# Gelu as tanh and GpSimd products, inverse deviation as a GpSimd power, in a vision transformer block

### What is the reference?

```python
def _gelu(x):
    return jax.nn.gelu(x, approximate=True)
def _layernorm(x, axis=-1, eps=1e-05):
    m = jnp.mean(x, axis=axis, keepdims=True)
    v = jnp.var(x, axis=axis, keepdims=True)
    return (x - m) / jnp.sqrt(v + eps)
...
    attn = jnp.einsum('bhle,bhse->bhls', Q, K) / scale
    topv, top_idx = jax.lax.top_k(attn, 26)
    sm = jax.nn.softmax(topv, axis=-1)
    attn_w = jnp.zeros_like(attn).at[bi, hi, li, top_idx].set(sm)
    out = jnp.einsum('bhls,bhse->bhle', attn_w, V)
...
    affinity = jax.nn.softmax(jnp.einsum('bsd,de->bse', x, gate_weight), axis=-1).transpose(0, 2, 1)
    gating, index = jax.lax.top_k(affinity, 24)
    x_in = jnp.take_along_axis(x[:, None, :, :], index[..., None], axis=2)
    h = jax.nn.gelu(jnp.einsum('bekd,edh->bekh', x_in, w1) + b1[None, :, None, :])
    x_e = jnp.einsum('bekh,ehd->bekd', h, w2) + b2[None, :, None, :]
    # weighted by gating and added back at the tokens' rows
```

### Which lines change?

ScalarE's Gelu becomes a copy and a square out of PSUM, and a tanh. GpSimd makes the cubic argument between them and the final product after them, each as a tensor_scalar and a tensor_tensor over one half (128x384). Layer norm's first estimate of the inverse deviation, an Ln and an Exp on ScalarE, becomes a power on GpSimd, ahead of the same Newton step. One table set is loaded at the start and none later.

```diff
-    EXP_LN_TABLES = "natural_log_exp_and_others"
+    EXP_TANH_TABLES = "exp_and_others"
...
             def refine(mvt, r, step, used, done, n):
                 var = mvt[:, :, 1]
-                pool.wait_ge(exped, 2 * n + 2)
+                pool.wait_ge(step, 2 * R * n + 2 * R)
+                pool.wait_ge(used, past(R * n))
+                pool.tensor_scalar(r[:, 3, :], var, EPS, None, ALU.add).then_inc(done, 1)
+                pool.tensor_scalar(r[:, 0, :], var, EPS, -0.5, ALU.add, ALU.mult).then_inc(done, 1)
+                pool.wait_ge(done, 9 * n + 1)
+                pool.tensor_tensor(r[:, 1, :], r[:, 3, :], minus_half[:, :], ALU.pow).then_inc(done, 1)
+                pool.wait_ge(done, 9 * n + 3)
                 pool.tensor_tensor(r[:, 4, :], r[:, 1, :], r[:, 1, :], ALU.mult).then_inc(done, 1)
-                pool.tensor_scalar(r[:, 0, :], var, EPS, -0.5, ALU.add, ALU.mult).then_inc(done, 1)
...
+                    if t in (1, 3) and s.runs(4):      # GpSimd
+                        a = t // 2
+                        n = 2 * s.group(4) + a
+                        pool.wait_ge(hid_copied, n + 1)
+                        pool.tensor_scalar(HGATE[:, hidden(a), :], HGATE[:, hidden(a), :], GELU_CUBE, 1.0,
+                                           ALU.mult, ALU.add).then_inc(cube_step, 1)
+                        pool.wait_ge(cube_step, 2 * n + 1)
+                        pool.tensor_tensor(HGATE[:, hidden(a), :], HGATE[:, hidden(a), :], HID[:, hidden(a), :],
+                                           ALU.mult).then_inc(cube_step, 1)
+                    if t in (4, 6) and s.runs(4):
+                        a = t // 2 - 2
+                        n = 2 * s.group(4) + a
+                        pool.wait_ge(tanh_made, n + 1)
+                        pool.tensor_scalar(HGATE[:, hidden(a), :], HGATE[:, hidden(a), :], 1.0, 0.5,
+                                           ALU.add, ALU.mult).then_inc(half_made, 1)
+                        pool.wait_ge(half_made, n + 1)
+                        pool.tensor_tensor(HID[:, hidden(a), :], HID[:, hidden(a), :], HGATE[:, hidden(a), :],
+                                           ALU.mult).then_inc(gelu_made, 1)
...
-            def inv_std(mvt, r, step, exped, refined, n):      # ScalarE
-                act.activation(r[:, 0, :], mvt[:, :, 1], ACT.Ln, bias=eps_col[:, 0:1]).then_inc(exped, 1)
-                act.wait_ge(exped, 2 * n + 1)
-                act.activation(r[:, 1, :], r[:, 0, :], ACT.Exp, scale=-0.5).then_inc(exped, 1)
...
-                    if t == 0 and s.runs(4):
-                        g = s.group(4)
-                        for a in range(2):
-                            act.wait_ge(m1_done, 2 * g + a + 1)
-                            act.wait_ge(m2_done, past(2 * g))
-                            act.activation(HID[:, NX // 2 * a:NX // 2 * (a + 1), :],
-                                           pD[a][:, 0:SLOTS].rearrange("p (e k) -> p e k", e=NX // 2),
-                                           ACT.Gelu_apprx_tanh).then_inc(gelu_made, 1)
-                        act.preload_act_table_set(EXP_LN_TABLES)
+                    if t in (0, 2) and s.runs(4):
+                        g, a = s.group(4), t // 2
+                        half = slice(NX // 2 * a, NX // 2 * (a + 1))
+                        src = pD[a][:, 0:SLOTS].rearrange("p (e k) -> p e k", e=NX // 2)
+                        act.wait_ge(m1_done, 2 * g + a + 1)
+                        act.wait_ge(m2_done, past(2 * g))
+                        act.activation(HID[:, half, :], src, ACT.Copy)
+                        act.activation(HGATE[:, half, :], src, ACT.Square).then_inc(hid_copied, 1)
+                    if t in (2, 4) and s.runs(4):
+                        a = t // 2 - 1
+                        n = 2 * s.group(4) + a
+                        half = slice(NX // 2 * a, NX // 2 * (a + 1))
+                        act.wait_ge(cube_step, 2 * n + 2)
+                        act.activation(HGATE[:, half, :], HGATE[:, half, :], ACT.Tanh, scale=GELU_SCALE) \
+                           .then_inc(tanh_made, 1)
```

More of the change, by code:

```diff
@@ L48, in vit_block @@
     EPS = 1e-5
-    EXP_LN_TABLES = "natural_log_exp_and_others"
+    EXP_TANH_TABLES = "exp_and_others"
+    GELU_CUBE = 0.044715
+    GELU_SCALE = 0.7978845608028654
     TILES = [("tail", 0, 0)]
@@ L101, in vit_block @@
         one_col = sb("one_col", [LC, 1])
-        eps_col = sb("eps_col", [LC, 1])
+        minus_half = sb("minus_half", [LC, R])
         X = sb("X", [SH * CP, G, XPAD + NP * IMG])
@@ L165, in vit_block @@
         HID = sb("HID", [D, NX, G * CAP])
+        HGATE = sb("HGATE", [D, NX, G * CAP])
         XE = XG[:, :, :, :].rearrange("p e i k -> p (e i k)").rearrange("p (i e k) -> p i e k", i=G, e=NX)
@@ L202, in vit_block @@
         stat_step = sem("stat_step")
-        var_exp = sem("var_exp")
         newton = sem("newton")
@@ L231, in vit_block @@
         stat2_step = sem("stat2_step")
-        var2_exp = sem("var2_exp")
         newton2 = sem("newton2")
@@ L261, in vit_block @@
         m1_done = sem("m1_done")
+        hid_copied = sem("hid_copied")
+        cube_step = sem("cube_step")
+        tanh_made = sem("tanh_made")
+        half_made = sem("half_made")
         gelu_made = sem("gelu_made")
@@ L428, in _ @@
             pool.memset(own_head[:, :], 1.0)
-            pool.memset(eps_col[:, :], EPS)
+            pool.memset(minus_half[:, :], -0.5)
             pool.memset(one_col[:, :], 1.0)
@@ L469, in _, with refine, hidden @@
                 .then_inc(const_step, 1)
-            def refine(mvt, r, exped, done, n):
+            def refine(mvt, r, step, used, done, n):
                 var = mvt[:, :, 1]
-                settle(pool, 2 * n + 2)
-                pool.wait_ge(exped, 2 * n + 2)
+                settle(pool, 2 * R * n + 2 * R, R * n)
+                pool.wait_ge(step, 2 * R * n + 2 * R)
+                pool.wait_ge(used, past(R * n))
+                pool.tensor_scalar(r[:, 3, :], var, EPS, None, ALU.add).then_inc(done, 1)
+                pool.tensor_scalar(r[:, 0, :], var, EPS, -0.5, ALU.add, ALU.mult).then_inc(done, 1)
+                settle(pool, 9 * n + 2)
+                pool.wait_ge(done, 9 * n + 1)
+                pool.tensor_tensor(r[:, 1, :], r[:, 3, :], minus_half[:, :], ALU.pow).then_inc(done, 1)
+                pool.wait_ge(done, 9 * n + 3)
                 pool.tensor_tensor(r[:, 4, :], r[:, 1, :], r[:, 1, :], ALU.mult).then_inc(done, 1)
-                pool.tensor_scalar(r[:, 0, :], var, EPS, -0.5, ALU.add, ALU.mult).then_inc(done, 1)
-                pool.wait_ge(done, 7 * n + 2)
+                pool.wait_ge(done, 9 * n + 4)
                 pool.tensor_tensor(r[:, 4, :], r[:, 4, :], r[:, 0, :], ALU.mult).then_inc(done, 1)
-                settle(pool, 7 * n + 3)
-                pool.wait_ge(done, 7 * n + 3)
+                settle(pool, 9 * n + 5)
+                pool.wait_ge(done, 9 * n + 5)
                 pool.tensor_scalar(r[:, 4, :], r[:, 4, :], 1.5, None, ALU.add).then_inc(done, 1)
-                pool.wait_ge(done, 7 * n + 4)
+                pool.wait_ge(done, 9 * n + 6)
                 pool.tensor_tensor(r[:, 2, :], r[:, 4, :], r[:, 1, :], ALU.mult).then_inc(done, 1)
-                pool.wait_ge(done, 7 * n + 5)
+                pool.wait_ge(done, 9 * n + 7)
                 pool.tensor_tensor(r[:, 3, :], mvt[:, :, 0], r[:, 2, :], ALU.mult).then_inc(done, 1)
-                settle(pool, 7 * n + 6)
-                pool.wait_ge(done, 7 * n + 6)
+                settle(pool, 9 * n + 8)
+                pool.wait_ge(done, 9 * n + 8)
                 pool.tensor_scalar(r[:, 3, :], r[:, 3, :], -1.0, None, ALU.mult).then_inc(done, 1)
+            def hidden(a):
+                return slice(NX // 2 * a, NX // 2 * (a + 1))
             def body(s):
@@ L494, in body @@
                     if t == 11 and s.runs(0):
-                        refine(mv, rstd, var_exp, newton, s.group(0))
+                        refine(mv, rstd, stat_step, xn_made, newton, s.group(0))
                     if t == 19 and s.runs(0):
@@ L508, in body @@
                     if t == 18 and s.runs(2):
-                        refine(mv2, rstd2, var2_exp, newton2, s.group(2))
+                        refine(mv2, rstd2, stat2_step, xn2_made, newton2, s.group(2))
                     if t == 4 and s.runs(3):
@@ L527, in body @@
                                            .broadcast_to([G * NX, NX, CAP]), ALU.mult).then_inc(spread_made, 1)
+                    if t in (1, 3) and s.runs(4):
+                        a = t // 2
+                        n = 2 * s.group(4) + a
+                        settle(pool, n + 1)
+                        pool.wait_ge(hid_copied, n + 1)
[7 more added lines that the diff above has]
+                        n = 2 * s.group(4) + a
+                        settle(pool, n + 1)
+                        pool.wait_ge(tanh_made, n + 1)
```

(34 more changed lines are left out.)

### Where does the old version spend its time?

The page is one execution under the profiler, slowest core; times in us unless marked ns, Lnnn a source line. Parts: engine busy times, 40 slices in busy tenths (PEclk is TensorE's granted clock), DMA queues, the critical chain, the costliest instruction groups (busy, mean ns, idle before and its releaser), DMA issues. The chain is left out here.

```text
span 2431.1 us, 65734 instructions
## 1 busy us (share of the span) xinstructions
PE 2073.5 (85%) x13225; PEld 1642.0 (68%) x13225; DVE 2167.3 (89%) x11528; ACT 1592.7 (66%) x5452; POOL 1628.5 (67%) x2402
## 2 busy tenths in 40 slices
PE   3578888888888888898898898898889899888898
PEld 2455676667766766777776677776667677666777
DVE  0799999999999999999989989898998989999930
ACT  1355777766667776666767766676775767777642
POOL 2466777776767777676777767676776767777641
PEclk8676898888988888887978878787987888899655
DMA  7543232444432234443224434223443312440000
GB/s 121 71 53 54 34 46 43 57 58 52 53 52 42 35 57 58 51 54 47 41 41 57 57 48 57 36 43 49 57 57 48 54 30 43 57 57 12 5 5 7
DMA packets 153257, 115.53 MB, mean 48 GB/s; under 512 B 13690, under 2 KB 148456, under 8 KB 152776
## 3 DMA queue, kind: packets, MB, share of 16 engines
q1 hardware_dynamic: 152776, 110.50, 33.0%
HBM read 90.98 MB, written 6.49 MB: 40 GB/s over the span
## 5 line engine op out<-in xcount | busy, mean ns | idle before, releaser
L545 POOL TENSOR_SCALAR left<-left,rinv 128x198 f32<-128x198 f32 x800 | 767.9, 960 | 528.0 <-DVE rinv L663 278.8
L597 DVE MATCH_REPLACE8 left<-top,left 128x198 f32<-128x198 f32 x2400 | 820.9, 346 | 3.3 <-issue 3.3
L584 DVE MAX8 top<-left 128x8 f32<-128x198 f32 x2400 | 772.9, 348 | 0.8 <-issue 0.2
L550 POOL TENSOR_TENSOR prob<-left,ex 128x198 f32<-128x198 f32 x800 | 484.9, 606 | 66.8
L749 ACT ACTIVATE ex<-pS,nmax 128x198 f32<-128x198 f32 x800 | 341.6, 427 | 232.8 <-DVE left L597 153.5
L963 PE MATMUL pS<-KT,QM 128*128 128x198 f32 x1024 | 314.0, 393 | 95.9 <-ACT ex L749 95.7
L756 ACT ACTIVATE extop<-top,nmax 128x26 f32<-128x26 f32 x800 | 251.2, 314 | 210.9 <-DVE top L584 207.7
L584 DVE MAX8 top<-pS 128x8 f32<-128x198 f32 x800 | 282.8, 353 | 115.4 <-issue 97.0
L1184 PE MATMUL pT<-ident,prob 128*99 128x128 f32 x1600 | 381.4, 325 | 0.0
L1184 PEld LDWEIGHTS pT<-ident,prob 128*99 128x99 f32 x1600 | 265.3, 198 | 95.2 <-issue 78.2
L1016 PE MATMUL pA<-tokWT,X 126*99 126x128 f32 (+1 forms) x1280 | 290.5, 362 | 31.9 <-DVE bias L572 24.1
(11 more groups left out here) (144 smaller groups left out, 3409.6 us busy)
## 6 DMA issues: line engine op xcount, KB each, us to landing
X<-in_x_dram SPq DMA_DIRECT2D x192, 150.1 KB
X<-in_x_dram SPq DMA_DIRECT2D x192, 149.3 KB
X<-in_x_dram SPq DMA_DIRECT2D x192, 148.5 KB
QM<-QT SPq DMA_DIRECT2D x256, 24.8 KB, 1.9
HR<-Hs SPq DMA_DIRECT2D x32, 198.0 KB
out_dram<-Y SPq DMA_DIRECT2D x32, 198.0 KB
PT<-in_L_tok_W_dram SPq DMA_DIRECT2D x1, 294.0 KB, 2.8
PT<-in_L_ffn_b_dram SPq DMA_DIRECT2D x6, 8.0 KB
```

The source lines that it names most:

```text
L545: pool.tensor_scalar(left[:, q.buf, :], left[:, q.buf, :], NEG, rinv[:, q.buf:q.buf + 1], ALU.is_equal, ALU.mult).then_inc(kept_made, 1)
L550: pool.tensor_tensor(prob[:, q.buf, :], left[:, q.buf, :], ex[:, q.buf, :], ALU.mult) \
L584: dve.max(top[:, q.buf, 8 * r:8 * r + 8], src).then_inc(top_found[r], 1)
L597: dve.match_replace(left[:, q.buf, :], what, src, NEG).then_inc(taken[r], 1)
```

### How fast was the old version?

| | before |
|---|---|
| median of 3 runs | 2434.62 us |
| span of the profiled execution | 2431.1 us |
| that execution's engines: VectorE / TensorE / GpSimd / ScalarE busy | 89% / 85% / 67% / 66% |
| idle of GpSimd before left (L545), times 800 | 528.0 us |
| Gelu (L881), 64 times | 30.1 us |
| Ln and Exp (L733, L735), 64 times each | 31.6 us |

### Did it help?

New time over old: 1.1343, so slower.

The changed kernel takes 2760.59 us (2753.88 to 2769.61, 4 runs) against 2433.8 us (the median of four runs of the kernel before): a ratio of 1.1343, 95% interval 1.1304 to 1.1383. That is 327 us more, inside the predicted range, and 21 us above the predicted time.

What follows compares the result with a forecast made beforehand. The prediction took VectorE to bound the steady part (busy 2167 of 2431 us). It added 29 groups x 10.5 us = 305 us of delay, with little in the tail, and predicted 2740 us, range 2610 to 2860.

Steps and rivals of the forecast that it cites:

- VectorE sets the pace, and what ScalarE saves lies off the path: Steady part: VectorE busy 2167 of 2431 us; removing ScalarE's table loads (82 us), Ln and Exp gives almost nothing.
- GpSimd's added busy time fits into its idle time; the delay until its product is ready does not: GpSimd's new Gelu passes: 307 us of load fits its idle time, but their latency holds up TensorE's second expert matmuls.
- GpSimd reaches its place only after what stands ahead of it: GpSimd reaches the new product's place only at 1057.1, then also owing two cube pairs; TensorE's second expert matmuls start at 1054.6.
- About 2.4 us for a pair of passes: GpSimd, 384 columns: tensor_scalar 1.2 to 1.7 us plus product 1.0 us, about 2.4 us a pair, four pairs a group.
- strongest way to the other side: GpSimd passes near 0.5 us, TensorE's lead absorbs latency: near 2425 us; chances given: faster 3%, within half a per cent 4%.
- The product ready 8.4 us after TensorE comes to it (1063 against 1054.6): First half: GpSimd's product comes near 1063, while TensorE starts the second expert matmuls at 1054.6 in the kernel before.
- The score 2 us after the product: TensorE after GpSimd's product: the attention score comes 2 us later, so VectorE stands still about 7.5 us.
- 11 us a group, less what other gaps absorb: VectorE's loss per group: 7.5 us at the first half, 3.5 us at the second; 10.5 us a group over 29 groups.
- The power's chain has over 1 us to spare: Layer norm: the unpriced power and two or three 0.2 us steps join a chain with over 1 us to spare.

### Why the prediction came out right, and what in it was off

The change makes the kernel 13.4% slower, 2760.59 against 2433.8 us. The main cause is shown. Every engine works through its program in order, a loop over steps of 25 slots with one attention tile a slot. TensorE waits, in slots 4 and 6 of each step, for a product that GpSimd makes late, once for each half of the experts' hidden layer; the attention score that VectorE needs next stands behind that wait. With this one wait taken away (TensorE read ScalarE's plain copy in place of the product) and every pass kept, the kernel took 2435.03 us against 2437.94 us for the kernel before beside it, a ratio of 0.9991 (0.9963 to 1.0018).

- **VectorE sets the pace, and what ScalarE saves lies off the path.** Right. In the run just named the table loads, the Gelu, the Ln and the Exp were gone, and it gained nothing. The forecast left out what ScalarE gets in their place: a copy, a square and a tanh take 94 us against the 144 us that go, and its busy time fell by 43 us only (1592.7 to 1549.5). The table load took 1.283 us in the trace before, and the next activation began 0.02 us after it. The Trainium skill, "ScalarE: Activation LUTs", section "What ACT_TABLE_LOAD costs", gives about 1283 ns for the load, and the trace agrees. The same section of the Trainium skill adds a drain of about 1380 ns to each switch, and there the trace differs: each of the 64 loads starts within 0.03 us of the end of the activation before it, and in 62 of them the next one starts within 0.02 us of the load's end. The measurement decides: a switch cost 1.3 us here.
- **GpSimd's added busy time fits into its idle time; the delay until its product is ready does not.** Right, and it was the step that decided the sign. GpSimd was busy 1898 us both in the changed kernel at 2761 us and in the one without the wait at 2435 us.
- **GpSimd reaches its place only after what stands ahead of it.** Right. In the changed kernel the tanh was ready 5.3 us in the mean before GpSimd began the passes that follow it for the first half, and 9.5 us for the second. With ScalarE's Gelu kept and only the release of TensorE passed through a pass of 0.19 us on GpSimd in the same slots, the kernel took 2563.61 us, 126 us more than before. With the changed kernel's last pair of passes one slot earlier it took 2563.08 us. So about two fifths of the loss come from the place in GpSimd's order alone, and the rest, about 200 us, comes with the passes that stand in that place and ahead of it. That split is a difference of two kernels, not a sum of independent terms. Part of the second half's lateness comes back from the first: GpSimd stood idle 4.4 us ahead of it in the mean, for a tile that VectorE had started late.
- **About 2.4 us for a pair of passes.** Off. The term was too large, as a pair took 1.51 us: the product of 384 columns took 0.99 us, as estimated at 1.0, but the tensor_scalar took 0.51 us where 1.2 to 1.7 was expected from a pass of 198 columns at 0.96 us. That pass compares and takes its factor from a tile; the new ones add and multiply with constants. Which of the two makes the difference is open. The forecast's strongest way to the other side had passes near 0.5 us and a lead of TensorE that absorbs the delay. The first half of it came true and the second did not: before, VectorE took the score about 1.5 us after it was ready (1056.39 and 1057.94), and TensorE waited 6.6 us in the mean for the first half. From 198 to 384 columns the product grows by 0.39 us, 2.1 ns a column. The Trainium skill, "GPSIMD Engine Reference", section "Elementwise — side-by-side cycle accounting", gives about 2.6 cycles an element for a two-input operation, at 1.2 GHz an estimate of 2.2 ns a column, and the trace agrees.
- **The product ready 8.4 us after TensorE comes to it (1063 against 1054.6).** Off, too late. TensorE waited 6.6 us in the mean for the first half and 1.5 us for the second.
- **The score 2 us after the product.** Off, the other way. From the release to the end of the score TensorE needed 3.25 us (1182.12 to 1185.37); before, the same stretch took 1.76 us (1054.63 to 1056.39). Behind the 6.12 us of idle time the granted clock was 0.50 up to the end of the score against 1.00 before, the lower level of 1.2 GHz, and eight expert matmuls took 1.78 us instead of 0.99. The Trainium skill, "TensorE: Matmul & The Clock Gate", section "What's actually happening", says that the gate goes by how busy the engine has been of late; this trace agrees.
- **11 us a group, less what other gaps absorb.** Close, and by luck in part, because errors of opposite sign cancel. VectorE lost 6.2 and 3.1 us a group at the two waits in the mean of the 29 groups whose steps hold attention tiles (7.5 and 3.5 were forecast; 5.59 and 3.75 in the step shown) and 1.7 us at the tiles right after, which the forecast did not have. Over the run, VectorE's idle time at that search rose by 304 us and the kernel's time by 327.
- **The power's chain has over 1 us to spare.** Right, but only just. Put in alone the power gave 2440.78 us, a ratio of 1.0004 (0.9982 to 1.0027), at 1.04 us a piece, a price the forecast did not have. In the first layer norm the 1.2 to 1.5 us of room were used up: ScalarE then began 0.03 to 0.04 us after the chain's last step.

How much of the 327 us the lower clock makes by itself was not isolated. An estimate: from the release to the end of the score TensorE took 3.15 us in the mean of all 64 halves against 1.81 us before, and 1.3 us more behind each of two waits in 29 groups is some 80 us. It is no upper bound, as VectorE also idled 49 us in all at the tiles right after, part of which can come from the same lower clock.

### What carries over to other kernels?

Before work is moved to an engine with idle time, look at where that engine stands in its program when the result is wanted, and at what stands behind the wait on the engine that wants it: here two passes of 0.19 us a group in the wrong slots cost 126 us. An in-order engine that feeds the bottleneck should wait only for results that are made well ahead; GpSimd's idle share of 33% said nothing about that. A saving on an engine that nobody waits for was worth nothing here, and the way to see whether a cost is load or latency is to keep the work and take the dependency away.

### What did the runs show of the hardware?

On GpSimd a power of 4 columns took 1.04 us, where a product of the same shape took 0.20 us. A tensor_scalar of 384 columns with two constants took 0.51 us, while one of 198 columns that compares and multiplies by a value from a tile took 0.96 us. A wait of about 6 us on TensorE cost more than its length, as the work behind it ran at the lower clock (eight matmuls in 1.78 us against 0.99). An activation table load took 1.28 us, and in 62 of 64 cases ScalarE idled no more than 0.03 us on either side of it.
